# The row of maxima in an attention stage: a transfer in place of TensorE products and a ScalarE copy

**Profile.** One profiled execution on the slowest core, in us unless ns is written; L12 is line 12 of the kernel. 1 busy time (PEld: TensorE's weight loads), 2 busy tenths in 40 slices (PEclk: granted clock), 3 DMA queues, 4 the chain that ended last, 5 costly groups with the idle time before them and its releaser, 6 DMA issues.

```text
span 667.5 us, 13157 instructions
## 1 busy us (share of the span) xinstructions
PE 636.1 (95%) x3676; PEld 523.8 (78%) x3676; DVE 552.4 (83%) x902; ACT 397.8 (60%) x596; POOL 292.8 (44%) x394
## 2 busy tenths in 40 slices
PE   2799899989999999999999999999999999999997
PEld 1466556656656556999899999999999999999996
DVE  5367789888889886777898998999899899895797
ACT  4576788887888874314546656655655655654220
POOL 5367677777777722004156344334335434212000
PEclk9799899999999998999999999999999999999999
DMA  6467344443444411035799999999999999972892
GB/s 209 138 196 234 111 135 125 136 132 119 132 137 127 125 46 50 1 131 177 229 262 306 292 305 286 293 289 297 303 282 285 310 297 287 296 220 94 320 356 95
DMA packets 88543, 136.29 MB, mean 204 GB/s; under 512 B 10840, under 2 KB 48728, under 8 KB 88512
## 3 DMA queue, kind: packets, MB, share of 16 engines
q1 hardware_dynamic: 81152, 111.79, 54.7%
q0 software_dynamic: 7360, 24.12, 10.8%
HBM read 99.70 MB, written 20.97 MB: 181 GB/s over the span
## 4 chain that ended last, share of the span: by engine, by line
PE 55%; DVE 6%; issue 2%; ACT 1%; DMA 1%; POOL 1%; POOLq 0%; DVEq 0%; ACTq 0%
PE ps_h L1586 11%; PE ps_h L1587 11%; PE ps_h L1588 11%; PE ps_y L1606 6%; PE ps_y L1607 6%; PE ps_y L1608 6%; DVE x L1452 1%; PE ps_o L738 1%; DMA xt<-ys 1%; DVE g_f L1266 1%; DVE x L1297 1%; PE ps_r L1665 1%; DVE x_lo L1253 0%; DVE g_lo L1275 0%; DMA ys<-y_sb,slots_out 0%
## 5 line engine op out<-in xcount | busy, mean ns | idle before, releaser
L1586 PE MATMUL ps_h<-x_hi,w_hi 128*128 128x256 f32 x744 | 210.2, 283 | 0.7 <-DVE g_f L1266 0.4
L1587 PE MATMUL ps_h<-x_lo,w_hi 128*128 128x256 f32 x744 | 209.6, 282 | 0.0
L1588 PE MATMUL ps_h<-x_hi,w_lo 128*128 128x256 f32 x744 | 208.7, 281 | 0.0
L1586 PEld LDWEIGHTS ps_h<-x_hi,w_hi 128*128 128x128 f32 x744 | 133.8, 180 | 5.2 <-issue 3.1
L1587 PEld LDWEIGHTS ps_h<-x_lo,w_hi 128*128 128x128 f32 x744 | 133.5, 179 | 1.3
L1588 PEld LDWEIGHTS ps_h<-x_hi,w_lo 128*128 128x128 f32 x744 | 134.3, 181 | 0.0
L738 PE MATMUL ps_o<-probs,v_t 128*128 128x512 f32 x256 | 120.1, 593 | 0.0
L570 DVE TENSOR_REDUCE qmax<-ps_max 128x2 fp32r<-128x1024 f32 x64 | 78.3, 1223 | 32.8 <-PE ps_max L694 31.4
L1066 POOL DMA_INDIRECT ys<-y_sb,slots_out x46 | 52.7, 1145 | 91.2 <-ACT y_sb L1177 78.9
L738 PEld LDWEIGHTS ps_o<-probs,v_t 128*128 128x128 f32 x256 | 48.8, 190 | 36.2 <-issue 30.7
L86 DVE TENSOR_TENSOR w_lo<-w_f,w_hi 128x1408 fp32r<-128x1408 f32 x48 | 75.7, 1617 | 1.3 <-ACT w_hi L75 1.3
(11 more groups left out here) (164 smaller groups left out, 1115.3 us busy)
## 6 DMA issues: line engine op xcount, KB each, us to landing
w_f<-in_L_ffn_w_dram SPq DMA_DIRECT2D x46, 704.0 KB, 4.4
w_f<-in_L_ffn_w_dram SPq DMA_DIRECT2D x23, 512.0 KB, 4.8
xt<-x_rows SPq DMA_DIRECT2D x176, 64.0 KB
xd<-in_x_dram SPq DMA_DIRECT2D x64, 128.0 KB, 2.7
kd<-in_ctx_dram SPq DMA_DIRECT2D x64, 128.0 KB, 2.7
w_f<-in_L_ffn_w_dram SPq DMA_DIRECT2D x23, 192.0 KB, 5.8
k_rows<-in_ctx_dram SPq DMA_DIRECT2D x64, 64.0 KB, 2.0
x<-in_x_dram SPq DMA_DIRECT2D x2, 2048.0 KB, 10.3
```

Source lines behind the costliest of these rows:

```text
L1586: nc.tensor.matmul(acc, hi[:, c, cols], x_hi[b][:, c, :], start=c == 0, stop=False)
L1587: nc.tensor.matmul(acc, hi[:, c, cols], x_lo[b][:, c, :], start=False, stop=False)
L1588: last = nc.tensor.matmul(acc, lo[:, c, cols], x_hi[b][:, c, :], start=False, stop=c == KC - 1)
```

**Old kernel.**

| what | value |
|---|---|
| median of 3 runs | 667.19 us |
| profiled execution, its own time | 669.31 us |
| its span | 667.5 us |
| PE busy | 636.1 us (95%) |
| VectorE (DVE) busy | 552.4 us (83%) |
| ScalarE (ACT) busy | 397.8 us (60%) |
| GpSimd (POOL) busy | 292.8 us (44%) |

**Task.**

```python
# x, ctx: (4, 512, 512) f32; 8 heads of 64 rows each, per batch
def xcond(q, k, v, k_length):              # q = layernorm(x), k = v = ctx
    s = SCALE * log(k_length)
    attn = einsum('bhdq,bhdk->bhqk', qh, kh)
    attn = softmax(s * attn, axis=-1)
    return einsum('bhqk,bhdk->bhdq', attn, vh)
x = x + xcond(layernorm(x), ctx, ctx, itok)
x = x + ffn(layernorm(x), ...)             # 8 routed experts, top 2, and a shared one
```

**Modification.** The four products of `spread_row` and the negated identity go, and so does ScalarE's copy. ScalarE's list now starts a transfer at the same place, from the 128 x 4 columns of `qmax` to the row of `q_lo`. `max_scores` takes every fourth query as a block, so that the four maxima of a partition lie side by side in the row (16 bytes each piece), and the row of ones in `k_h1` becomes minus ones. `scores_low` waits for the landing of the transfer.

```diff
         def max_row(i, p):
-            act.wait_ge(row_ready, 2 * i + p + 1)
-            nc.scalar.activation(q_lo[p][DH:DH + 1, :], ps_max[0:1, 0, :], ACT.Copy).then_inc(row_made, 1)
+            if not isinstance(i, int) or i >= 1:
+                act.wait_ge(s_ready, 2 * (2 * i + p - 1))
+            act.wait_ge(max_taken, 2 * (2 * i + p) + 2)
+            nc.scalar.dma_start(q_lo[p][DH:DH + 1, :].bitcast(F32).rearrange("o (r c) -> o r c", c=KC),
+                                qmax[p][:, :].bitcast(F32)).then_inc(row_landed[p], 16)
...
-            nc.vector.tensor_scalar(k_h1[p][DH:DH + 1, :], zeros_f[DH:DH + 1, :], 1.0, None,
+            nc.vector.tensor_scalar(k_h1[p][DH:DH + 1, :], zeros_f[DH:DH + 1, :], -1.0, None,
...
         def take_max(i, p, half):
             dve.wait_ge(max_ready, 2 * (2 * i + p) + half + 1)
+            if half == 0 and (not isinstance(i, int) or i >= 1):
+                dve.wait_ge(row_landed[p], 16 * i)
...
-            if half == 0 and (p or not isinstance(i, int) or i >= 1):
-                pe.wait_ge(row_made, 2 * i + p)
             for j in range(2):
-                last = nc.tensor.matmul(ps_max[:, j, :], q_hi[p][:, bass.ts(2 * half + j, P)], k_hl[p][:, :],
+                last = nc.tensor.matmul(ps_max[:, j, :], q_hi[p][:, 2 * half + j:L:KC], k_hl[p][:, :],
                                         start=True, stop=True)
             last.then_inc(max_ready, 1)
-
-        def spread_row(i, p):
-
-            pe.wait_ge(max_taken, 2 * (2 * i + p) + 2)
-            for c in range(KC):
-                last = nc.tensor.matmul(ps_max[0:1, 0, bass.ts(c, P)], qmax[p][:, c:c + 1], neg_ident[:, :], start=True,
-                                        stop=True)
-            last.then_inc(row_ready, 1)
...
         def scores_low(i, p):
 
-            pe.wait_ge(row_made, 2 * i + p + 1)
+            pe.wait_ge(row_landed[p], 16 * (i + 1))
...
             weigh_values(i, p, b, [1, 2, 3])
-            if within(i, p, 2):
-                spread_row(i + 1, p)
```

More of the change, by code:

```diff
@@ L138, in attention_block @@
     gate_sb = sb("gate_sb", [E, L])
-    neg_ident = sb("neg_ident", [P, P], F32R)
     zeros_f = sb("zeros_f", [P, L])
@@ L183, in attention_block @@
     max_taken = sem("max_taken")
-    row_ready = sem("row_ready")
-    row_made = sem("row_made")
+    row_landed = [sem(f"max_row_landed{p}") for p in range(2)]
     v_made = sem("v_made")
@@ L538, in _ @@
         nc.vector.tensor_reduce(gate_sum[:, :], ident[:, :].rearrange("p (c e) -> p e c", c=KC)[:, 0:E, :], AX.X, ALU.add)
-        nc.vector.tensor_scalar(neg_ident[:, :], ident[:, :], -1.0, None, ALU.mult).then_inc(consts_made, 1)
         def head_stats(i, p):
@@ L755, in step @@
             weigh_values(i, p, b, [1, 2, 3])
-            if within(i, p, 2):
-                spread_row(i + 1, p)
         pe.wait_ge(ident_made, 1)
-        pe.wait_ge(consts_made, 7)
+        pe.wait_ge(consts_made, 6)
         max_scores(0, 0, 0)
@@ L767, in _ @@
         max_scores(0, 0, 1)
-        spread_row(0, 0)
         scores_high(0, 0)
@@ L772, in _ @@
         max_scores(0, 1, 1)
-        spread_row(0, 1)
         for i in range(4):
@@ L785, in attention_block @@
     keep["heads"] = NH
-    keep["done"] = {"row": row_made, "k_low": klo_made, "q_low": qlo_made, "weighed": pv_done, "numer": numer_made,
+    keep["done"] = {"max": max_taken, "k_low": klo_made, "q_low": qlo_made, "weighed": pv_done, "numer": numer_made,
                     "sums": sums_turned, "x_hat": xhat_made, "xt": xt_made, "xn": xhat_stored, "xn_last": last_stored, "pad": pad_stored,
@@ L1670, in at @@
             return isinstance(s, int) and s == G - NA
-        pe.wait_ge(first["row"], NH)
+        pe.wait_ge(first["max"], 2 * NH)
         logits(0)
```

**Predicted.** TensorE sets the pace now, but the transfer was taken to close a longer loop, 4.99 + 2.0 = 7.0 us a step against 6.65; weighted to about 0.3 us more in 30 steps, +9 us, giving 676 us, range 655 to 691.

**Outcome.** Run time went up by 0.89%.

The kernel with the transfer takes 674.32 us (median of 7 runs, 670.63 to 676.47) against 667.19 us before (7 runs, 665.36 to 670.47). The ratio is 1.0089 with a 95% interval of 1.0055 to 1.0124: slower by about 7 us.

The account below looks back on a forecast made before the run.

Parts of the forecast that it names:

- A small loss in each of 30 steps: Attention stage: each step about 0.3 us longer, in 30 steps +9 us; slower by over 0.2% had chance 0.67.
- a longer loop in every step: Low scores through ScalarE's copies to the transfer's landing: 4.99 + 2.0 = 7.0 us a step, 0.35 us more than now.
- the early start: ScalarE's queue starts the transfer with the copy, 0.62 us earlier: step 6.4 us; with faster landing about 6.2; faster overall, 0.27.
- The estimate of 2.0 us to landing: Transfer of the row of maxima: about 2.0 us to land, taken from a 64 KB row, despite 16-byte pieces.
- The 0.64 us that dropping the four products was to free: TensorE, spread from 186.04 to next scores at 186.68: 0.64 us a step freed, 19 us in 30 steps if nothing else bound.
- the short step of 6.65 us: Attention stage, TensorE: time from one L722 to the next before the change, taken as the present step.

**Why the time came out near the forecast, and the reason did not.**

The forecast was 676 us and 674.3 us was measured, against 667.2 us before; the direction and the size were right, but the mechanism behind them was not. A small loss in each of 30 steps was forecast and a large one in a few early steps was measured, so it is luck that the number came so near.

**The main cause.** A few early rows of maxima are issued while bulk loads of megabytes (x and the shared expert's weights) are in flight, and TensorE, which needs the row within the step, stands and waits. In the changed kernel's trace two rows between 41 and 66 us took 4.7 and 7.4 us to land instead of the usual 1.9, and TensorE idled 2.4 and 4.8 us for them. A third, at the very start, took 6.2 us, but the kernel before loses most of that time there too. With the transfer for the first eight heads alone the kernel took 676.5 us against 665.85 us for the kernel before in the same session; with it for the other 24 alone, 665.6 us. With all bulk loads landed before the first head, the transfer version took 681.6 us and the version with products and copy 683.7 us; TensorE's waits for rows fell from 12.8 to 1.4 us. So the loss is the meeting of a latency-bound transfer and bulk loads. It isn't a cost of the transfer by itself.

**The clock made it larger.** After each of the two waits the products run at about half speed for some microseconds: the four low scores take 2.10 us instead of 1.10. That fits the lower of the two levels, 1.2 instead of 2.4 GHz; the mean granted clock is 0.74 between 40 and 50 us and 0.76 between 60 and 70 us, against 1.00 in both before. From the low scores at 46.22 to the next high scores at 53.29 pass 7.07 us, and 4.43 us where no wait came before (55.10 to 59.53), so the clock costs 2.6 us there, and by the same reading (66.28 to 73.56 against 75.37 to 79.82) 2.8 us the second time. Waits of 7.2 us and slow products of 5.4 us are 12.6 us; the kernel was 11.5 us behind at the seventh head. In the next step the kernel before stalled too, as its ScalarE waited 3.73 us for a load of keys, and the gap fell to 7.5 us. Shorter quiet steps brought it to the 5.5 us by which the profiled spans differ.

**The step of the forecast that failed: a longer loop in every step.** It said that the transfer could start only behind ScalarE's exponents and copies, so that each step would grow from 6.65 to about 7.0 us, +0.3 us in 30 steps. The transfer starts earlier: at 191.21 us, 0.44 us before the key copy, at 191.65, that stands ahead of it in ScalarE's list. In the steps between, it starts 0.3 to 0.7 us after the copy of 0.62 us has begun (184.75 us against 184.48, for one), which is nearer to what was forecast. In both kinds it lands ahead of the low scores. A quiet step takes 6.94 us on average (110.39 to 221.49 us, 16 steps) against 7.04 us before (103.28 to 215.95 us), so steps got shorter. The forecast had named the early start as a possibility and given it too little weight.

**What was right.** The estimate of 2.0 us to landing holds for a quiet row: the median is 1.9. The forecast noted that the queues are shared, but it took one number for all steps; the rows that counted took 4.7 and 7.4 us. This is the term that had to be told apart by what is in flight.

**The 0.64 us that dropping the four products was to free were 0.40.** The forecast took the time from the start of the spread's first product to the start of the high scores, 186.04 to 186.68 us. But the first product behind the value products (`weigh_values`) is shown as starting 0.03 us after the last of them, while value products start every 0.43 us. So the start of that first product says little about when TensorE is free. The last value product, the product behind it, and the second of the high scores, after and then before:

```profile
178.13 0.59 PE L730 MATMUL ps_o<-probs,v_t 128*128 128x512 f32 x1
178.16 0.80 PE L706 MATMUL ps_s<-q_hi,k_hl 128*128 128x512 f32 x1
...
178.80 0.40 PE L706 MATMUL ps_s<-q_hi,k_hl 128*128 128x512 f32 x1
```
```profile
186.01 0.59 PE L738 MATMUL ps_o<-probs,v_t 128*128 128x512 f32 x1
186.04 0.62 PE L702 MATMUL ps_max<-neg_ident,qmax 128*1 128x128 f32 x1
...
187.08 0.40 PE L714 MATMUL ps_s<-q_hi,k_hl 128*128 128x512 f32 x1
```

From the first of these to the last pass 0.67 us after and 1.07 us before, so the spread cost 0.40 us of a step. Only 0.10 us of a step was gained on average in the quiet part. Steps come in pairs there, and the forecast's sum took the short step of 6.65 us for all of them. Five of eight short ones went from 6.65 to between 6.24 and 6.40 us, about the 0.40 us that was freed; the last three took 6.46 to 6.59 us. The long ones, of some 7.2 to 8.0 us, grew by 0.09 us on average. TensorE waits there for VectorE's maxima, and these waits of the weight loads of `max_scores` grew from 12.1 to 16.8 us between 110 and 216 us:

```profile
PEld ps_max L694 <- DVE qmax L570: 12.1, 15, 1.9
```
```profile
PEld ps_max L694 <- DVE qmax L572: 16.8, 15, 2.0
```

The first line is the kernel before and the second the kernel after.

**What the stride costs.** A weight load of `max_scores`, which now takes every fourth query, takes 314 ns instead of 187. Between the high and the low scores this costs nothing: from the second product of the high scores to the first of the low ones, with two rough products between, pass 1.17 us after (178.80 to 179.97) and before (187.08 to 188.25). Where the rough scores come out of a wait, it shows: from the first of them to the next value product pass 0.69 us (182.60 to 183.29) instead of 0.58 us (190.47 to 191.05). The Trainium skill, page "SBUF — State Buffer", section "Specifications (TRN2)", says that memory lines are 16 bytes long and that each crossing into a new line costs a penalty. Here each of the strided columns lies 16 bytes from the last, and the trace agrees: 314 against 187 ns.

**What to carry to other kernels.**

Before a product and a copy on an engine are replaced by a small transfer on the path of every step, price the transfer twice: by its landing on quiet queues, and by its landing behind the largest load that can be in flight then. Splitting the bulk load moved the time little here (671.6 us, against 665.6 us for the kernel before with the same split), as each part still delayed a row; what took the loss away was to keep the old way for the heads that run beside the loads, or to have no bulk load beside them. Neither came out ahead of the kernel before: the first took 665.6 us against 665.85 us, and the second 681.6 us, since all waits for the loads at the start. A wait on TensorE can also cost its clock: here 7.2 us of idling were followed by slow products that cost 5.4 us more.

**What the runs showed of the hardware that was not expected.**

A transfer of 2 KB on its own queue did not slip in between the packets of another. In the 4.2 us from 58.8 to 63 us none of its 144 packets moved, while the other queue moved 368 packets, 1.48 MB, at 97.2% of the engines; then all 144 went within 3.4 us. The number of packets ahead does not decide it: beside a row issued at 191.21 us, which landed after the usual 1.9 us, the other queue moved 344 packets from 191.2 to 192.3 us, but these held 0.16 MB and took 49% of the engines. What held the row back in those 4.2 us, the engines' order or the making of its descriptors, was not tried.

The Trainium skill, page "DMA: Bandwidth & Descriptors", section "Issuing engines are not separate DMA queues", says that transfers started by different engines end up on the same 16 DMA engines and interleave. The trace agrees: once the row had begun, 84 of its packets moved beside 152 of the other queue between 63 and 64 us. The Trainium skill, page "DMA: Bandwidth & Descriptors", section "Queues, rings and completion order", says that each engine takes turns between its queues, a whole packet at a time, and that such a packet is typically some 9 to 17 descriptors. If each packet of the profile is one descriptor, as the row's 144 (128 pieces of 16 bytes and 16 of 4) suggest, 368 of them are 23 for each engine, which by an estimate from that figure is one to three turns. So the delay does not contradict the rule, and no run here shows that it is the reason.

A single large packet on one engine seems to be enough to make a row late. Of the row issued at 100.55 us, 135 packets moved between 101.6 and 102.0 us and the last 9, a sixteenth of the row, only after 102.7 us. Beside them ran a single packet of an instruction queue (0.02 MB, 2.1% of the 16 engines between 100.5 and 103.9 us, which is one engine for 1.1 us). This row took 3.3 us to land, and TensorE waited 0.74 us for it. That the one caused the other was not tried.

A transfer in ScalarE's list was issued 0.65 us before the start of the activation written ahead of it (177.44 against 178.09 us), so its place in the list was not the time of its start.
